# Mixture of experts: seven half blocks at the end, tables in two parts, another order of the first blocks

**Profile.** The page is one execution under the profiler, slowest core; times in us unless marked ns, Lnnn a source line. Parts: engine busy times, 40 slices in busy tenths (PEclk is TensorE's granted clock), DMA queues, the critical chain, the costliest instruction groups (busy, mean ns, idle before and its releaser), DMA issues.

```text
span 589.4 us, 17639 instructions
## 1 busy us (share of the span) xinstructions
PE 499.1 (85%) x4818; PEld 393.2 (67%) x4819; DVE 494.2 (84%) x1504; ACT 397.4 (67%) x938; POOL 353.7 (60%) x338
## 2 busy tenths in 40 slices
PE   1788788898888988656889999999999999888883
PEld 1556566665666555424769999999999998556662
DVE  1488889888988888878369999999999999579997
ACT  2777676767777775548367777777777776677771
POOL 5222778777878887767117777777777777600000
PEclk9998899899999999868899999999999999999998
DMA  8475565555655564533343323323322311099812
GB/s 264 156 204 173 180 180 192 182 179 183 196 183 183 183 216 122 167 129 106 94 130 92 90 84 94 91 85 87 100 84 78 103 44 46 12 300 299 274 58 72
DMA packets 86232, 83.92 MB, mean 142 GB/s; under 512 B 8412, under 2 KB 66418, under 8 KB 86194
## 3 DMA queue, kind: packets, MB, share of 16 engines
q1 hardware_dynamic: 77266, 65.78, 36.9%
q0 software_dynamic: 8928, 17.67, 9.1%
HBM read 52.73 MB, written 27.41 MB: 136 GB/s over the span
## 4 chain that ended last, share of the span: by engine, by line
PE 46%; DVE 19%; issue 12%; POOL 9%; ACT 8%; DMA 3%; SPq 1%; DVEq 1%; ACTq 1%; POOLq 0%
PE ps L1311 10%; POOL expert_rows L445 6%; PE ps L1295 5%; PE ps L1314 5%; PE ps L1297 5%; PE ps L1296 5%; PE ps L1146 4%; DVE x_all L1008 3%; PE ps L1284 3%; DVE h_lo L894 2%; PE ps L1173 2%; ACT h_hi L549 2%; DVE work L662 2%; ACT adj_sb L548 1%; DVE work L652 1%
## 5 line engine op out<-in xcount | busy, mean ns | idle before, releaser
L466 POOL DMA_INDIRECT expert_out<-y_sb,dest x142 | 163.6, 1152 | 67.8 <-DVE y_sb L1054 35.9
L445 POOL DMA_INDIRECT expert_rows<-xr,idx x128 | 136.9, 1069 | 54.1 <-issue 34.8
L613 ACT ACTIVATE adj_sb<-ps,b 128x256 f32<-128x256 f32 x284 | 111.5, 476 | 58.0 <-PE ps L1297 47.8
L1311 PE MATMUL ps<-w,h_hi 128*128 x568 | 97.4, 273 | 0.9 <-issue 0.7
L1030 DVE TENSOR_TENSOR h_lo<-adj_sb,h_hi 128x1024 f16<-128x1024 f32 x71 | 87.0, 1225 | 2.5
L1295 PE MATMUL ps<-xb,w 128*128 128x256 f16 x284 | 77.5, 273 | 1.6 <-ACT xb L622 0.6
L1314 PE MATMUL ps<-w,h_lo 128*128 x568 | 78.0, 219 | 0.0
L1296 PE MATMUL ps<-xb,w 128*128 128x256 f16 x284 | 77.4, 273 | 0.0
L1297 PE MATMUL ps<-xb,w 128*128 128x256 f16 x284 | 77.4, 273 | 0.0
L1173 PE MATMUL ps<-work 128*128 128x128 f32 x512 | 64.7, 287 | 1.7 <-issue 1.4
L1173 PEld LDWEIGHTS ps<-work 128*128 128x128 f32 x512 | 61.8, 201 | 2.7 <-issue 2.5
(11 more groups left out here) (166 smaller groups left out, 1166.5 us busy)
## 6 DMA issues: line engine op xcount, KB each, us to landing
adj_sb<-in_adj_dram SPq DMA_DIRECT2D x16, 1024.0 KB
work<-expert_rows SPq DMA_DIRECT2D x71, 130.0 KB, 2.2
work<-in_x_dram SPq DMA_DIRECT2D x32, 256.0 KB
work<-expert_out SPq DMA_DIRECT2D x16, 512.0 KB, 5.8
x_all<-work SPq DMA_DIRECT2D x16, 256.0 KB
xn_t<-xc SPq DMA_DIRECT2D x16, 256.0 KB
xcb<-xn_t SPq DMA_DIRECT2D x16, 256.0 KB, 3.6
out_dram<-x_all SPq DMA_DIRECT2D x16, 256.0 KB, 2.6
```

Source lines behind the costliest of these rows:

```text
L445: pool.indirect_dma_start(rows, bass.IndirectOffsetOnAxis(ap=idx[:, p, j:j + 1], axis=0), xr[:, p, j % T].bitcast(I32), None).then_inc(sca ...
L466: pool.indirect_dma_start(ytok, bass.IndirectOffsetOnAxis(ap=dest[:, 2 * k + h:2 * k + h + 1], axis=0), y_sb[:, k % SAVES, h], None, bound ...
L613: last = act.activation(h_sb[:, q, c, 0:BLK], ps[:, 2 * q + c // 2, (c % 2) * BLK:(c % 2 + 1) * BLK], ACT.Gelu, bias=b1[:, bass.ds(e * FC ...
L1311: pe.matmul(ps[:, 4 + q, 2 * s * D:2 * (s + 1) * D], h_hi[:, q, c, s * P:(s + 1) * P], w, start=(c == 0 and s == 0), stop=False)
```

**Old kernel.**

| | before |
|---|---|
| median of the runs | 590.97 us |
| profiled execution | 591.53 us, span 589.4 us |
| TensorE busy | 499.1 us (85%) |
| VectorE busy | 494.2 us (84%) |
| ScalarE busy | 397.4 us (67%) |
| GpSimd busy | 353.7 us (60%) |
| chain that ended last | PE 46%, DVE 19%, issue 12%, POOL 9%, ACT 8% |

**Reference program.**

```python
gelu = lambda t: jax.nn.gelu(t, approximate=False)
shared = gelu(x @ W1s + b1s) @ W2s + b2s            # 128 -> 512 -> 128
rw = jax.nn.softmax(x @ Wr, axis=-1)                # 8 experts
topw, topi = jax.lax.top_k(rw, 2)
topw = topw / jnp.sum(topw, axis=-1, keepdims=True)
mask = jnp.sum(jax.nn.one_hot(topi, E) * topw[..., None], axis=-2)
h = gelu(jnp.einsum('bsd,edf->bsef', x, W1p) + b1p)
priv = jnp.einsum('bsef,efd->bsed', h, W2p) + b2p
routed = jnp.einsum('bsed,bse->bsd', priv, mask)
return shared + routed
```

**Change tried.** There are still 71 blocks, but only the first 64 hold 256 rows; the last 7 hold 128. An expert's full pairs of 128-row halves become large blocks and an odd half becomes one small block (or fills a large place that is left). So the tables count pairs and single halves, with twice as many numbers in the widest operations, and they are made in two parts with the split of shared batch 1 between them. In the blocks that are written out behind TensorE's loop, the expert number comes from the packed table, one load for two blocks, as within the loop; this loop has one turn of eight blocks less. The first transposes and the first two ups come ahead of the down of the last early batch, and its sum on VectorE behind the first destinations.

```diff
-    NK = (2 * NB * S - E) // BLK + E
+    NBIG = 2 * NB * S // BLK
+    NK = NBIG + E - 1
...
+        def halves(k):
+
+            return 1 if known(k) and k >= NBIG else BLK // P
...
-                for h in range(2):
+                for h in range(halves(k)):
                     pool.indirect_dma_start(ytok, bass.IndirectOffsetOnAxis(ap=dest[:, 2 * k + h:2 * k + h + 1], axis=0),
...
             act.wait_ge(tables, TABLES)
-            act.wait_ge(sh_split, EARLY)
...
             for k in range(2):
+                act.wait_ge(sh_split, EARLY - 1 + k)
                 gelu(k, k, True)
                 xb_to_sbuf(k + 2, k, False)
...
             count_out()
-            make_tables()
+            make_tables(True)
             shared_split(1)
+            make_tables(False)
             shared_out(0)
             for q in range(2):
                 dve.wait_ge(x2_saved[q], 16 * NB // 2)
             for b in range(2, EARLY):
                 shared_split(b)
                 shared_out(b - 1)
-            shared_out(EARLY - 1)
-
-
-            dve.wait_ge(sh_down, EARLY)
             def split(k, q, first):
...
-                dve.tensor_copy(h_hi[:, q, :, 0:BLK], h_sb[:, q, :, 0:BLK]).then_inc(split_hi, 1)
+                n = halves(k) * P
+                dve.tensor_copy(h_hi[:, q, :, 0:n], h_sb[:, q, :, 0:n]).then_inc(split_hi, 1)
...
             compare(0, 0, 0, GROUP)
             destinations(0, 0, GROUP)
+            shared_out(EARLY - 1)
             for k in range(SAVES + 1):
                 block(k)
...
-            for b in range(EARLY):
+            for b in range(EARLY - 1):
                 shared_down(b, b % 2, b < 2)
                 if b + 2 < EARLY:
                     shared_up(b + 2, False)
...
             pe.wait_ge(tables, TABLES)
             pe.wait_ge(w_low, E + 1)
-            pe.wait_ge(sh_h, FC * EARLY)
-            pe.wait_ge(sh_comb, EARLY)
...
             turn_rows(0, 0, 0, True)
             turn_rows(1, 0, 1, True)
+            pe.wait_ge(sh_h, FC * EARLY)
             for k in range(2):
                 up(expert(k), k, k, True)
                 turn_rows(k + 2, 0, k + 2, False)
+            shared_down(EARLY - 1, (EARLY - 1) % 2, False)
+            pe.wait_ge(sh_comb, EARLY)
...
-            turns = (NK - 6) // SLOTS
+            turns = (NBIG - 6) // SLOTS
...
             for k in range(SLOTS * turns + 2, NK):
+                if k % 2 == 0:
+                    four = pe.value_load(tab_four[0:1, bass.ds(k, 1)], min_val=0, max_val=E ** 4 - 1)
                 if k + 2 < NK:
-                    up(expert(k + 2), k + 2, k % 2, False)
+                    up(four // E ** (k % 2 + 2) % E, k + 2, k % 2, False)
...
-                down(expert(k), k, k % 2, False)
+                down(four // E ** (k % 2) % E, k, k % 2, False)
```

More of the change, by code:

```diff
@@ L51, in build @@
     RW = 2 * D + META
-    NK = (2 * NB * S - E) // BLK + E
+    NBIG = 2 * NB * S // BLK
+    NK = NBIG + E - 1
     PADROW = E * REG
-    MAXB = NB * S // BLK
+    HALVES = NB * S // P
     SPARE = 2 * NB * S
@@ L81, in build @@
         iota_e = sb("iota_e", [P, T, E])
-        blk_iota = sb("blk_iota", [P, NK])
-        cap_iota = sb("cap_iota", [P, MAXB])
+        pair_key = sb("pair_key", [P, NBIG + E])
+        single_key = sb("single_key", [P, NK])
+        pair_row = sb("pair_row", [P, NK])
+        reg_pad = sb("reg_pad", [P, E])
+        cap_iota = sb("cap_iota", [P, HALVES])
         lower = sb("lower", [P, E, E])
@@ L140, in build @@
         t_last = sb("t_last", [P, E])
[L141 to L148, removed]
+        t_cmp = sb("t_cmp", [P, E, HALVES])
+        t_half = sb("t_half", [P, E])
+        t_num = sb("t_num", [P, 2, E])
+        t_low = sb("t_low", [P, 2, E, E])
+        t_start = sb("t_start", [P, 2, E])
+        t_end = sb("t_end", [P, 2, E])
+        t_val = sb("t_val", [P, 2, E])
+        t_first = sb("t_first", [P, 1])
+        t_skey = sb("t_skey", [P, NK])
+        t_past = sb("t_past", [P, NK, 2, E])
+        t_eraw = sb("t_eraw", [P, NK, 2])
         t_used = sb("t_used", [P, NK])
+        t_pe = sb("t_pe", [P, NK])
+        t_se = sb("t_se", [P, NK])
         t_off = sb("t_off", [P, NK])
@@ L188, in build @@
             sem("xc_turned"), sem("xc_out"), sem("logits_done"), sem("gap_exp"), sem("rank_done"), sem("route"), sem("rows_go"))
-        counted, count_done, pad_rows, tables = sem("counted"), sem("count_done"), sem("pad_rows"), sem("tables")
+        counted, count_done, pad_rows, tables, tables_low = sem("counted"), sem("count_done"), sem("pad_rows"), sem("tables"), sem("tables_low")
         rows_in, y_saved, rows_turned, xb_out = [sem(f"rows_in{r}") for r in range(SLOTS)], [sem(f"y_saved{r}") for r in range(SAVES)], sem("rows_turned"), sem("xb_out")
@@ L196, in build, with saved @@
             sem("sh_up"), sem("sh_h"), sem("sh_split"), sem("sh_down"), sem("sh_comb"), sem("sh_add"))
-        TABLES = 13
+        TABLES = 15
+        def halves(k):
+            return 1 if known(k) and k >= NBIG else BLK // P
+        def saved(k):
+            return 16 * sum(halves(j) for j in range(k % SAVES, k, SAVES))
         def back(half, par, n):
@@ L342, in block_in @@
                     sp.wait_ge(rows_turned, k - SLOTS + 1)
-                sp.dma_start(rows_sb[:, r].bitcast(I32), rows[bass.ds(row, BLK), :].rearrange("(s p) c -> p s c", p=P)).then_inc(rows_in[r], 16)
+                n = halves(k)
+                sp.dma_start(rows_sb[:, r, 0:n].bitcast(I32), rows[bass.ds(row, n * P), :].rearrange("(s p) c -> p s c", p=P)).then_inc(rows_in[r], 16)
             for k in range(SLOTS):
@@ L423, in _ @@
                 pool.memset(lower[:, e, 0:e], 1.0).then_inc(const_made, 1)
+            pool.iota(pair_key[:, 0:NBIG], [[1, NBIG]], base=0, channel_multiplier=0, allow_small_or_imprecise_dtypes=True).then_inc(keys_made, 1)
+            pool.iota(pair_key[:, NBIG:NBIG + E], [[1, E // 2], [0, 2]], base=NBIG, channel_multiplier=0, allow_small_or_imprecise_dtypes=True).then_inc(keys_made, 1)
+            pool.iota(pair_row[:, 0:NBIG], [[BLK, NBIG]], base=-PADROW, channel_multiplier=0, allow_small_or_imprecise_dtypes=True).then_inc(keys_made, 1)
+            pool.iota(pair_row[:, NBIG:NK], [[P, E - 1]], base=BLK * NBIG - PADROW, channel_multiplier=0, allow_small_or_imprecise_dtypes=True).then_inc(keys_made, 1)
+            pool.memset(single_key[:, NBIG - 1:NBIG], float(2 * NBIG + E - 1)).then_inc(keys_made, 1)
+            pool.iota(single_key[:, NBIG:NK], [[1, E - 1]], base=2 * NBIG, channel_multiplier=0, allow_small_or_imprecise_dtypes=True).then_inc(keys_made, 1)
+            pool.iota(reg_pad[:], [[REG, E]], base=-PADROW, channel_multiplier=0, allow_small_or_imprecise_dtypes=True).then_inc(keys_made, 1)
             def rsqrt1(half, par):
@@ L612, in gelu @@
                         act.wait_ge(up_done, 2 * k + c // 2 + 1)
-                    last = act.activation(h_sb[:, q, c, 0:BLK], ps[:, 2 * q + c // 2, (c % 2) * BLK:(c % 2 + 1) * BLK], ACT.Gelu,
+                    last = act.activation(h_sb[:, q, c, 0:n], ps[:, 2 * q + c // 2, (c % 2) * BLK:(c % 2) * BLK + n], ACT.Gelu,
                                           bias=b1[:, bass.ds(e * FC + c, 1)], scale=1.0 / WS)
@@ L621, in xb_to_sbuf @@
                     act.wait_ge(up_done, 2 * (k - 1))
-                act.activation(xb[:, q].rearrange("p h s -> p (h s)"), ps[:, 6 + q].bitcast(F16)[:, 0:2 * BLK], ACT.Copy).then_inc(xb_out, 1)
+                n = halves(k) * P
+                if n == BLK:
+                    act.activation(xb[:, q].rearrange("p h s -> p (h s)"), ps[:, 6 + q].bitcast(F16)[:, 0:2 * BLK], ACT.Copy).then_inc(xb_out, 1)
+                else:
+                    act.activation(xb[:, q, :, 0:n], ps[:, 6 + q].bitcast(F16)[:, 0:2 * BLK].rearrange("p (h s) -> p h s", h=2)[:, :, 0:n], ACT.Copy).then_inc(xb_out, 1)
             xb_to_sbuf(0, 0, True)
@@ L626, in _ @@
             for k in range(2):
+                act.wait_ge(sh_split, EARLY - 1 + k)
                 gelu(k, k, True)
                 xb_to_sbuf(k + 2, k, False)
-            with act.Fori(1, NK // 2 - 1) as half:
+            with act.Fori(1, NBIG // 2 - 1) as half:
                 for q in range(2):
@@ L632, in _ @@
                     xb_to_sbuf(2 * half + q + 2, q, False)
-            for k in range(2 * (NK // 2 - 1), NK):
+            for k in range(2 * (NBIG // 2 - 1), NK):
                 gelu(k, k % 2, False)
@@ L918, in count_out @@
                 dve.tensor_copy(tab_pad[:], t_last[:]).then_inc(pad_rows, 1)
[L920 to L960, removed]
@@ new lines, in make_tables @@
+            def make_tables(first):
+                if first:
+                    dve.wait_ge(const_made, 19 + E - 1)
+                    dve.wait_ge(keys_made, 7)
+                    dve.tensor_tensor(t_cmp[:], cap_iota[:].unsqueeze(1).to_broadcast([P, E, HALVES]),
```

(82 more changed lines are left out.)

15 lines of the change are left out of this document (8 added, 7 removed).

**Effect.** Change in run time: -1.4%.

The changed kernel takes 582.61 us in the median (581.56 to 583.45, 4 runs) beside 589.98 us for the old one (588.14 to 590.97): a ratio of 0.986, with an interval of 0.9831 to 0.9889. Some 7.4 us are gone, where 12.5 us were forecast; the time lies inside the forecast range (574 to 584.5 us), near its upper end. The profiled execution after has a span of 581.6 us (589.4 us before).

The account below looks back on a forecast made before the run. The prediction took TensorE to bound the kernel between routing and the last shared batches. Terms of 7 + 0.5 + 2 + 3 = 12.5 us off 590.97 gave 578.5 us, with 574 to 584.5 us in 8 of 10 cases.

Parts of the forecast that it names:

- A whole block costs 2.84 us, and TensorE bounds it: Block loop: TensorE busy all of 20.00 us, 7.0 blocks at 2.84 us each, so rows taken out are on the path.
- A half block at 1.8 us, saving 7 us in all: Tail: each of seven half blocks takes 1.8 us, not 1.4, saving 1.04 us each, 7 us together.
- The packed numbers, taken as 0.5 us: Written-out blocks: packed expert numbers shorten the register work between them by perhaps 0.5 us.
- a slower outcome in which fixed costs keep half blocks at 2.84 us: Tail and head: also, the second table part delays batch 2's split and row loads, some 4 us; 595 us; slower 0.03.
- GpSimd's lag, taken as 2 us: Tail: GpSimd's saves end 6.2 us after VectorE's last result; one save a block keeps up, gaining 2 us.
- Tables in two parts and the new order, taken as 3 us: Head: shared batch 1's split starts 2 us earlier, first transposes and ups precede the last early down; 3 us together.
- the second part falls into time in which VectorE waited: Head: the second table part, some 7.5 us, falls largely into VectorE's waits, 5.06 us before one split alone.
- The order of the first blocks: Head: first blocks' transposes and ups run before the last early down; counted within the 3 us for the head.

**Why the prediction was right in its direction and too large.**

The forecast was 12.5 us: 7 us from the half blocks, 0.5 us from packed expert numbers, 2 us from GpSimd's saves and 3 us from the tables and the order of the first blocks. The main cause of the 7.4 us measured (589.98 to 582.61 us): seven of 71 blocks do half the work at the end of a loop that TensorE bounds, and the packed expert numbers keep that gain from being eaten by register loads. With the seven blocks made whole again the kernel took 590.26 us, 0.4% under the old one and not 1.4%. With half blocks but one register load for each expert number in the 13 blocks written out behind the loop it took 593.78 us, 0.35% over the old one. Neither brings the gain alone.

- **A whole block costs 2.84 us, and TensorE bounds it: right.** In the old loop TensorE was busy all of 20.00 us in a stretch of 20 us. In the changed kernel whole blocks in mid-loop keep steps of 2.85 us.
- **A half block at 1.8 us, saving 7 us in all: the direction was right, the term was mis-sized.** The half blocks take 2.26 us each, and their seven steps save 4.3 us against 20.15 us before. Another 1.0 us comes ahead of them, since the half-size ups of blocks 64 and 65 stand between the downs of whole ones. That makes 5.3 us, of which 0.4 us stay when the blocks are made whole again (25.45 us for these nine steps, beside 25.86 before and 20.53 after): the half rows are worth 4.9 us, not 7. The estimate counted matmul columns and the chain through gelu and split, and left out the expert number. TensorE waits for the register load before the matmuls that use it. In whole blocks of the loop, queued matmuls cover one load for two blocks: steps are 2.85 us, and TensorE is busy for 20.00 of 20 us in the changed kernel too (440 to 460 us). In half blocks every second step is 0.8 us longer. With a constant expert number the half blocks took 2.00 us each; what remains above 1.8 us is in two steps that wait for saves and in the last, where the first up of the last stage stands ahead of the down.
- **The packed numbers, taken as 0.5 us: right against the old tail, and far from their worth in the new one.** The old kernel had five written-out whole blocks, and there the loads cost little: with whole blocks and packed numbers its last seven steps went from 20.15 to 19.74 us. The new one has 13 written-out blocks. With single loads the seven last steps took 2.83 us each, as long as the whole blocks of the old kernel (2.88 us), and the kernel 1.0035 of the old time instead of 0.986. The whole blocks suffered as well: the six steps before took 19.53 us, not 15.85 us. So two loads a block cost some 0.6 us in whole and in half blocks alike, and what matters is how many blocks are written out with single loads, not only how short they are. The prediction named a slower outcome in which fixed costs keep half blocks at 2.84 us; here is such a cost, and the packed numbers averted it.
- **Loads can't be moved for nothing.** With the four packed numbers loaded two to a block during earlier whole blocks the half blocks took 14.31 us, not 15.81 us, but the six steps before them 17.05 us, not 15.85 us, and the kernel did not get faster. The Trainium skill, on its page "DMA: Bandwidth & Descriptors", section "Latency and other measured facts", gives a `tensor_load` a floor of about 600 ns. It does not say that this holds for a load of a kernel's own value like these; the trace agrees in size: with single loads TensorE was idle 0.65 and 0.48 us in the two gaps of a half block.
- **GpSimd's lag, taken as 2 us: right in its mechanism, and 1.2 us of it shown.** It ended 6.2 us after the last result before, and 1.75 us after it now; VectorE's wait of 3.72 us for the gathered rows is gone. From the last result to the end it is 2.7 us less. But with whole blocks again, GpSimd lagged by 5.6 us and this stretch took 80.9 us, beside 82.35 before and 79.6 after. So 1.2 of the 2.7 us hang on the half blocks; what made the other 1.5 us is open.
- **Tables in two parts and the new order, taken as 3 us: wrong, 0.1 us.** The sizes were right: the first part took 4.8 us, the second 7.2 us (estimated at 7.5 us). The step that failed is that the second part falls into time in which VectorE waited. It falls ahead of the split of shared batch 2, which now starts 5.1 us later after the start of the tables. TensorE waited 4.46 us for it, and the down behind that wait ran at a granted clock of 0.51, in 5.0 us and not 2.8 us. In the old kernel the down of batch 1 paid the same after a wait of 3.90 us. With matmuls filling this wait the down ran at the full clock and the first block's split came 2.4 us sooner, close to the 3 us forecast. The kernel as a whole was not clearly faster for it (582.21 us, ratio 0.9848 beside 0.986); in the profiled execution a down in the last stage fell to the lower clock in its turn, and the last stage took 1.7 us longer.
- **The order of the first blocks** shows no gain: with the old order put back, the first split came 30.05 us after the start of the tables, 30.14 us with the new one, and the ratio was the same 0.986. The first ups do run earlier, and block 0's gelu was done at 296.43. But the last early down then stands ahead of block 0's split (300.77), through the sum on VectorE that waits for it. So the split of batch 1 won 2 us, the split of batch 2 and the slow down behind it lost them again.
- **A gain that was not forecast:** from the split of block 0 to the result of block 61 the profiled execution is 0.7 us shorter; 0.5 us of that stay with the blocks made whole again, and the cause is open. This and the open 1.5 us of the last stage are luck for the forecast, since no step of it leads there: the parts of its terms that the runs show are 4.9, 0.4, 1.2 and 0.1 us, 6.6 us together.

What stays open: how often the first down of the last stage falls to the lower clock in unprofiled executions (it did in two of the eight profiled ones), and so how much of the 2.4 us at the head could be kept. Nor was a kernel run in which block 0's split stands ahead of the last early sum on VectorE.

**What to carry to other kernels.**

When a block is made smaller, price what does not shrink with it. Here a register load for two blocks, which queued matmuls covered in whole blocks, came into the open in half blocks and took 0.26 us of each. With a load for each expert number the whole gain was lost, and whole blocks lost as much as half ones: count the loads of every block that is written out. When a long table computation is cut in two, see which engine waits for what stands behind the second part: a wait moved is not a wait removed, and here the lower clock of TensorE moved along with it.

**What the runs showed of the hardware.**

- A wait of 1.89 us ahead of a down left TensorE at the full clock; waits of 3.90 us (the old kernel) and 4.46 us (the changed one and its variants without the filling) were followed by downs of 4.3 to 5.3 us at a granted clock of 0.50 to 0.64. The last stage's first down had the same wait of 1.60 or 1.61 us in all eight profiled executions. It ran in 2.8 us at the full clock in six of them and in 4.5 us (granted clock 0.62) in two: the kernel with filled waiting time and the one with a load for each expert number. The wait alone does not tell which it will be.
- With a register load for each expert number, gaps of 0.88 and 0.70 us between matmul starts opened in a half block, where neighbours are 0.06 us apart; TensorE was idle 0.65 and 0.48 us of them. With a constant expert number in place of the packed ones, four of seven half blocks took 1.8 us.
- The first stage, the same code in every kernel but for a few constants made on GpSimd, ended between 267.8 and 275.0 us in the eight profiled executions. That spread is as large as the whole gain, so in single executions the gain shows only when the stages are timed from their own start.
